# Values products moved into the row steps, their use one step later, and the weight product formed at the start

**Profile.** One profiled execution on the slowest core, in us unless ns is written; L12 is line 12 of the kernel. 1 busy time (PEld: TensorE's weight loads), 2 busy tenths in 40 slices (PEclk: granted clock), 3 DMA queues, 4 the chain that ended last, 5 costly groups with the idle time before them and its releaser, 6 DMA issues.

```text
span 1663.0 us, 30424 instructions; the slowest of 8 cores (1640.4 to 1663.0 us)
## 1 busy us (share of the span) xinstructions
PE 1475.2 (89%) x7386; PEld 672.1 (40%) x7386; DVE 1202.6 (72%) x2381; ACT 998.9 (60%) x1588; POOL 605.6 (36%) x1030
## 2 busy tenths in 40 slices
PE   4998878878888888677999999999999999999996
PEld 1443433333334443332344444444444444444442
DVE  1414776665766677588888888888888898888853
ACT  0023555544565555587676777777777768767742
POOL 5000111110111111366555555555555556544411
PEclk9998999898998999799999999999999999999998
DMA  9712667774454567521002102102021121101020
GB/s 173 120 51 76 233 215 256 243 225 175 175 195 172 179 209 234 127 65 33 1 27 58 52 26 71 39 27 84 27 68 42 43 67 39 39 26 52 26 90 38
DMA packets 82591, 170.35 MB, mean 102 GB/s; under 512 B 39120, under 2 KB 39408, under 8 KB 82416
## 3 DMA queue, kind: packets, MB, share of 16 engines
q1 hardware_dynamic: 67120, 128.54, 24.4%
q0 software_dynamic: 15296, 39.87, 9.6%
HBM read 141.11 MB, written 41.96 MB: 110 GB/s over the span
## 4 chain that ended last, share of the span: by engine, by line
PE 57%; DVE 13%; issue 11%; DMA 7%; ACT 7%; POOL 3%; DVEq 1%; SPq 1%; ACTq 0%; POOLq 0%
PE bank L671 22%; PE bank L634 19%; PE bank L451 7%; DMA STA<-w1t 3%; PE bank L487 3%; PE bank L509 2%; POOL F_y L1378 2%; DVE F_y L954 2%; PE bank L550 2%; ACT F_z L1215 2%; PE bank L463 2%; DMA STA<-w2t 1%; ACT F_g L1227 1%; DVE misc L839 1%; DMA s_xln<-XS 1%
## 5 line engine op out<-in xcount | busy, mean ns | idle before, releaser
L634 PE MATMUL bank<-F_xq,W1q 128*128 128x512 bf16 (+1 forms) x2048 | 497.3, 387 | 2.0 <-DVE F_hs L945 2.0
L671 PE MATMUL bank<-W2q,F_g 128*128 128x512 fp8e4 x2048 | 478.3, 379 | 5.0 <-ACT F_g L1236 5.0
L1378 POOL TENSOR_TENSOR F_y<-F_y,F_z 128x512 f32<-128x512 f32 (+1 forms) x256 | 346.9, 1355 | 289.1 <-ACT F_z L1215 288.3
L634 PEld LDWEIGHTS bank<-F_xq,W1q 128*128 128x128 fp8e4 x2048 | 200.6, 99 | 248.7 <-issue 25.6
L671 PEld LDWEIGHTS bank<-W2q,F_g 128*128 128x128 bf16 x2048 | 200.4, 98 | 249.0 <-issue 9.9
L1207 ACT ACTIVATE F_y<-F_hs,cols 128x512 f32<-128x512 f32 x256 | 184.7, 721 | 191.9 <-DVE F_hs L945 178.2
L945 DVE TENSOR_TENSOR F_hs<-bank,F_m 128x512 f32<-128x512 f32 (+1 forms) x256 | 175.9, 687 | 99.7 <-PE bank L634 82.9
L1227 ACT ACTIVATE F_g<-F_y,cols 128x512 bf16<-128x512 f32 x256 | 184.3, 720 | 27.7 <-DVE F_y L954 26.6
L954 DVE SCALAR_TENSOR_TENSOR F_y<-F_hs,cols,F_y 128x512 f32<-128x512 f32 (+1 forms) x256 | 192.7, 753 | 1.7 <-POOL F_y L1378 1.7
L1029 DVE TENSOR_TENSOR F_u<-F_g,F_sbc 128x512 int8<-128x512 bf16 x256 | 191.9, 754 | 1.5 <-ACT F_sbc L1243 1.5
L1236 ACT CAST F_g<-F_u 128x512 bf16<-128x512 int8 x256 | 154.8, 605 | 46.6 <-DVE F_u L1029 46.1
(11 more groups left out here) (126 smaller groups left out, 1491.5 us busy)
## 6 DMA issues: line engine op xcount, KB each, us to landing
STA<-w1t SPq DMA_DIRECT2D x64, 512.0 KB, 6.2
STA<-w2t SPq DMA_DIRECT2D x48, 512.0 KB, 6.0
XS<-x SPq DMA_DIRECT2D x32, 512.0 KB, 4.5
s_xln<-XS POOLq DMA_DIRECT2D x32, 512.0 KB, 4.5
F_xt<-s_xln SPq DMA_DIRECT2D x32, 512.0 KB, 4.0
out<-F_xt SPq DMA_DIRECT2D x32, 512.0 KB, 2.6
XT<-xt POOLq DMA_DIRECT2D x32, 256.0 KB, 13.5
s_xqT<-XQG POOLq DMA_DIRECT2D x32, 256.0 KB, 3.4
```

Source lines behind the costliest of these rows:

```text
L634: mm = pe.matmul(out=B[4 + (n + 2) % 3][:, 0:w], lhsT=W1q[:, e8, s * 128:(s + 1) * 128], rhs=F_xq[c % 2][:, e8, 0:w], start=(e8 == 0), sto ...
L671: mm = pe.matmul(out=B[2 * (j % 2) + h][:], lhsT=F_g[:, grow(c, cs), t * 128:(t + 1) * 128], rhs=W2q[:, cs, h * 512:(h + 1) * 512], start= ...
L1378: pool.tensor_tensor(out=y, in0=y, in1=F_z[n % 2][:, a:512], op=ALU.add).then_inc(tap0_done, 1)
```

**Starting point.**

| | us |
|---|---|
| median of 3 runs (lowest, highest) | 1665.46 (1655.86, 1814.97) |
| the profiled execution | 1664.57 |
| its span, slowest core | 1663.0 |
| the eight cores' spans | 1640.4 to 1663.0, clock 0.961 to 0.971 |
| TensorE matmuls busy | 1475.2 (89%) |
| VectorE busy | 1202.6 (72%) |
| ScalarE busy | 998.9 (60%) |
| GpSimd busy | 605.6 (36%) |

**Task.**

```python
q = X Wq^T + bq; k = X Wk^T + bk; v = X Wv^T + bv
scores = q k^T / 32, masked where key > query
attn = softmax(scores, axis=-2)        # over the queries of one key
x = layernorm(X + attn v)
# feed-forward, both products with 8-bit tokens and ternary weights
h = bit_linear(x, w1); h = depthwise_conv1d(h, conv_w, conv_b); h = silu(h)
x = layernorm(x + bit_linear(h, w2))
```

**Patch.**

- GpSimd's queue loads WkB and WqB first, slice by slice, then XT, then WvT. Each pair of slices has its own semaphore.
- TensorE begins with G. Eight groups at a time accumulate in the eight banks, the slice loop outside, so that a slice's 8 matmuls run when it lands; the other eight groups follow. Then come the bias products, the first U block and `scores(0)`.
- The value products of the first sequence move into the steps: `v_product(I)` in step I for all rows (in step 1 also row 0), where before only rows 16 to 31 had been there, one step earlier. They use banks 6 and 7.
- `values(I-1)` runs in step I, so there is a step 32. With it residual, normalisation, quantisation, transposes, the stores and the loads of X each come one step later. In step 16 `values(15)` goes ahead of `v_product(16)`.
- ScalarE evicts both U products ahead of the exponentials. `weight_sums`, `weight_means` and `spread_means` go ahead of `row_bias(16)`.

The diff, with unchanged lines cut:

```diff
@@ -220,7 +220,7 @@
     cols_in = signal("cols_in"); bvb_in = signal("bvb_in")
-    wv_in = signals("wv_in", ECH); wqk_in = signal("wqk_in"); xtile_in = signals("xtile_in", NT)
+    wv_in = signal("wv_in"); wqk_in = signals("wqk_in", ECH); xtile_in = signals("xtile_in", NT)
     bhi_done = signal("bhi_done"); blo_done = signal("blo_done")
@@ -373,8 +373,8 @@
                 load_weights(4 * I + k)
-            if 1 <= I < NR - 1:
-                load_x(I + 1)
+            if I >= 2:
+                load_x(I)
 
@@ -434,21 +434,16 @@
         def v_product(g):
-            b, t = divmod(g, NT)
-            if b == 0:
-                pe.wait_ge(xtile_in[t], 16)
+            t = g % NT
             for h in range(2):
-                if b:
-                    bk = 6 + h
-                elif g >= 2:
-                    bk = 2 * (g % 2) + h
-                    pe.wait_ge(v_done, 2 * (g - 2) + h + 1)
+                if g == 1:
+                    pe.wait_ge(v_done, h + 1)
                 else:
-                    bk = 2 * (g % 2) + h
+                    pe.wait_ge(u_done, min(2 * max(g, 1) + 9 + h, 64))
+                if g == 0 and h == 0:
+                    pe.wait_ge(wv_in, 16 * ECH)
                 for e8 in range(ECH):
-                    if g == 0 and h == 0:
-                        pe.wait_ge(wv_in[e8], 16)
-                    mm = pe.matmul(out=B[bk][:], lhsT=XT[:, t, e8, :],
+                    mm = pe.matmul(out=B[6 + h][:], lhsT=XT[:, t, e8, :],
                                    rhs=WvT[:, e8, h * 512:(h + 1) * 512],
@@ -456,9 +451,9 @@
             b, g = divmod(gg, 4)
-            if b and f == 0:
+            if f == 0:
                 for t in range(4 * g, 4 * g + 4):
-                    pe.wait_ge(xtile_in[t], 32)
+                    pe.wait_ge(xtile_in[t], 16 * (b + 1))
             for e8 in range(ECH):
@@ -479,9 +474,9 @@
             pe.wait_ge(u_done, 8 * (g // 4 + 1))
-            if g == NT:
+            if t == 0:
                 for i in range(NT):
-                    pe.wait_ge(xtile_in[i], 32)
+                    pe.wait_ge(xtile_in[i], 16 * (g // NT + 1))
             for ci, (a, n) in enumerate(chunks):
@@ -501,7 +496,7 @@
                     pe.wait_ge(xres_done, 2 * (g - 1) + h + 1)
-                if g == NT + 8 and h == 1:
+                if g == NT + 7 and h == 1:
                     pe.wait_ge(m1t_done, 1)
@@ -520,20 +515,28 @@
 
-        for g in range(NT):
-            v_product(g)
-        pe.wait_ge(consts_done, 4)
-        pe.wait_ge(ksum_done, 2)
-        pe.matmul(out=B[4][:, 0:1], lhsT=full127[:], rhs=mc(KSUM),
-                  start=True, stop=True).then_inc(kap_mm, 1)
-        pe.wait_ge(wqk_in, 16 * 16)
+        for r in range(2):
+            for hc in range(ECH):
+                if r == 0:
+                    pe.wait_ge(wqk_in[hc], 32)
+                for m in range(8):
+                    a, h = divmod(8 * r + m, 2)
+                    if r and hc == 0:
+                        pe.wait_ge(g_act if m % 2 else g_dve, m // 2 + 1)
+                    mm = pe.matmul(out=B[m][:],
+                                   lhsT=WkB[:, hc, a * 128:(a + 1) * 128],
+                                   rhs=WqB[:, hc, h * 512:(h + 1) * 512],
+                                   start=(hc == 0), stop=(hc == ECH - 1))
+                    if hc == ECH - 1:
+                        mm.then_inc(g_mm, 1)
         pe.wait_ge(blo_done, 2)
-        pe.wait_ge(v_done, 2 * NT)
+        pe.wait_ge(g_dve, 5)
         for f in range(ECH):
...
                           rhs=bk2[:, hc, :], start=(hc == 0), stop=(hc == ECH - 1))
+        pe.wait_ge(g_act, 5)
         for f in range(ECH):
@@ -541,17 +544,11 @@
         mm.then_inc(cw_mm, 1)
-        pe.wait_ge(kap_done, 1)
-        for n in range(16):
-            a, h = divmod(n, 2)
-            if n >= 4:
-                pe.wait_ge(g_act if n % 2 else g_dve, n // 2 - 1)
-            for hc in range(ECH):
-                mm = pe.matmul(out=B[4 + n % 4][:],
-                               lhsT=WkB[:, hc, a * 128:(a + 1) * 128],
-                               rhs=WqB[:, hc, h * 512:(h + 1) * 512],
-                               start=(hc == 0), stop=(hc == ECH - 1))
-            mm.then_inc(g_mm, 1)
+        pe.wait_ge(consts_done, 4)
+        pe.wait_ge(ksum_done, 2)
+        pe.wait_ge(g_dve, 6)
+        pe.matmul(out=B[2][:, 0:1], lhsT=full127[:], rhs=mc(KSUM),
+                  start=True, stop=True).then_inc(kap_mm, 1)
         pe.wait_ge(g_dve, 8)
@@ -559,54 +556,53 @@
         pe.wait_ge(wlo_done, 1)
+        pe.wait_ge(kap_done, 1)
         pe.wait_ge(u_done, 8)
...
         scores(0)
-        for I in range(NR):
+        for I in range(NR + 1):
             if I < NR - 4:
-                if I >= 3:
-                    pe.wait_ge(xqstg_done, I - 2)
-                if I >= 16:
-                    pe.wait_ge(v_done, 2 * (I - 15))
+                if I >= 4:
+                    pe.wait_ge(xqstg_done, I - 3)
+                if I >= 2:
+                    pe.wait_ge(v_done, 2 * I)
                 u_product(2 * I + 8)
+                if I == NT:
+                    pe.wait_ge(wsum_done, 1)
+                    pe.wait_ge(xres_done, 2 * (NT - 1))
+                    pe.matmul(out=B[5][0:1, 0:2], lhsT=onescol[:], rhs=wsum[:],
+                              start=True, stop=True).then_inc(wsum_mm, 1)
+                    pe.wait_ge(rw_done, 1)
+                    pe.matmul(out=B[5][:, 0:4], lhsT=ones1[:], rhs=mw[:],
+                              start=True, stop=True).then_inc(mwb_mm, 1)
                 pe.wait_ge(r_done, I + 1)
                 u_product(2 * I + 9)
-            if 15 <= I < NR - 1:
-                if I < NR - 4:
-                    pe.wait_ge(u_done, 2 * I + 10)
+            elif I < NR:
+                pe.wait_ge(xqstg_done, I - 3)
+                pe.wait_ge(r_done, I + 1)
+            if I == NT:
+                pe.wait_ge(mwb_done, 1)
+                values(I - 1)
+            if I == 1:
+                v_product(0)
+            if 1 <= I < NR:
+                v_product(I)
+            if I >= 3:
+                pe.wait_ge(v_done, min(2 * I + 1, 2 * NR))
+                if I == NR:
+                    pe.wait_ge(xqstg_done, NR - 3)
+                xq_transposes(I - 3, X6)
+            if I == NT + 8:
+                pe.wait_ge(xres_done, 2 * (I - 1))
+                turn_maxima(0, B[5])
+            if I >= 1 and I != NT:
+                values(I - 1)
+            if I < NR - 1:
+                if I:
+                    pe.wait_ge(v_done, 2 * I + 2)
                 else:
-                    pe.wait_ge(xqstg_done, I - 2)
-                    pe.wait_ge(r_done, I + 1)
-                pe.wait_ge(xtile_in[I - 15], 32)
-                v_product(I + 1)
-            if I == NT:
-                pe.wait_ge(wsum_done, 1)
-                pe.wait_ge(xres_done, 2 * NT)
-                pe.matmul(out=B[5][0:1, 0:2], lhsT=onescol[:], rhs=wsum[:],
-                          start=True, stop=True).then_inc(wsum_mm, 1)
-            if I >= 2:
-                if 15 <= I < NR - 1:
-                    pe.wait_ge(v_done, 2 * (I + 1) + 1)
-                elif I < NR - 4:
-                    pe.wait_ge(u_done, 2 * I + 9)
-                else:
-                    pe.wait_ge(xqstg_done, I - 2)
-                xq_transposes(I - 2, X6)
-            if I == NT:
-                pe.wait_ge(rw_done, 1)
-                pe.matmul(out=B[5][:, 0:4], lhsT=ones1[:], rhs=mw[:],
-                          start=True, stop=True).then_inc(mwb_mm, 1)
-                pe.wait_ge(mwb_done, 1)
-            if I == NT + 8:
-                pe.wait_ge(xres_done, 2 * I)
-                turn_maxima(0, B[5])
-            values(I)
-            if I < NR - 1:
-                if 15 <= I:
-                    pe.wait_ge(v_done, 2 * (I + 1) + 2)
-                else:
-                    pe.wait_ge(u_done, 2 * I + 10)
+                    pe.wait_ge(u_done, 10)
                 pe.wait_ge(r_done, I + 1)
@@ -726,17 +722,14 @@
                 dve.wait_ge(v_mm, 2 * g + h + 1)
-                bk = 6 + h if b else 2 * (g % 2) + h
                 dve.tensor_tensor(out=v_tile(g)[:, h * 512:(h + 1) * 512],
-                                  in0=B[bk][:], in1=BVB[:, h * 512:(h + 1) * 512],
+                                  in0=B[6 + h][:], in1=BVB[:, h * 512:(h + 1) * 512],
                                   op=ALU.add).then_inc(v_done, 1)
 
-        dve.wait_ge(bvb_in, 16)
-        for g in range(NT):
-            v_add(g)
-        dve.wait_ge(kap_mm, 1)
-        dve.tensor_scalar(out=mc(KAP), in0=B[4][:, 0:1], scalar1=1.0 / 127.0,
-                          scalar2=None, op0=ALU.mult).then_inc(kap_done, 1)
+        for n in range(0, 16, 2):
+            dve.wait_ge(g_mm, n + 1)
+            dve.tensor_copy(out=GM[:, n // 2, 0:512], in_=B[n % 8][:]
+                            ).then_inc(g_dve, 1)
```

(102 more changed lines are left out.)

**Forecast.** It took TensorE as 89% busy but uneven, with a two-step loop, not an engine, bounding the first sequence. Terms -58.1 - 1.8 + 3.9 + 1.5 - 31.4 - 2.2 + 6.3 = -81.8 took 1664.6 to 1583; own range 1570 to 1600.

**Outcome.** The kernel now needs 4.7% less time.

The median is 1581.72 us (four runs, 1579.77 to 1584.79) against 1661.92 in the runs of the kernel before made beside them (four, 1655.86 to 1814.97): a ratio of 0.9531, interval 0.9490 to 0.9572. The profiled execution took 1580.81 with a span of 1579.2 (core 2). The forecast was 1583.

What follows compares the result with a forecast made beforehand.

Steps and rivals of the forecast that it cites:

- The start: Everything up to the first scores: V's 57.57 us leave and G's slices load first, minus 58.1.
- U's first block took 15.4: At the start: U's first block takes 15.4 to the first scores as before, putting them at 73.7 with 0.3 of waits.
- Steps 0 to 3: First three steps: 14.3, 18.4 and 15.5, together 48.2 against 50.05, minus 1.8.
- Steps 3 to 15: First sequence: V mostly fills TensorE's idle time, 15.6 a step, 187.2 against 183.31, plus 3.9.
- paid in full: Rival for the first sequence: transfers and TensorE's longer list don't mesh, 18.7 a step, total 1620; chance 0.15.
- 15.25 (nothing is lost): Lower bound for steps 3 to 15: the step stays at the existing loop's 15.25.
- The transfer loop: First sequence: normalise, store, load of X, weight tiles, reductions to next normalisation, a loop over two steps, 15.25 a step.
- Steps 15 to 17: Between the sequences: step 15 takes 22.0, step 16 25.1 with the weight means' round trips, together 47.1, plus 1.5.
- Steps 17 to 28: Second sequence: TensorE's wait of 2.6 a step goes, 15.3 a step, 168.3 against 199.70, minus 31.4.
- VectorE [...] works [...] 14.3 a step, so it is late next: Second sequence: VectorE, less waits of 27.6 and 15.2, works 14.3 a step; a microsecond for meshing makes 15.3.
- The joint: Mark 31 to the first feed-forward product: the token load stands behind the last load of X, 23.5 against 17.2, plus 6.3.
- Hides behind that: At the joint: step 32 ends at about mark + 18.6, covered by the 23.5 to the first product.

Runs made afterwards that it cites:

- e8: Changed kernel with TensorE's 16 waits for the XT tiles moved from ahead of the first scores to ahead of the seventh U product; 1584.29 us, ratio 0.9560.
- e1b: Changed kernel with the first sequence's value products, their additions and the order of weight transfers back at the start, second run; 1640.88 us, ratio 0.9892.
- e6: Changed kernel with VectorE's addition to V ahead of the step's first weight tile in the first sequence; 1596.17 us, ratio 0.9617.
- e5: Changed kernel with only half the columns of weight tiles 4 to 63 transferred, so the output differs; 1579.48 us, ratio 0.9534.
- e10: Changed kernel with the two small VectorE operations that release bank 7 moved ahead of the residual's statistics; 1574.24 us, ratio 0.9489.
- e11: Changed kernel with ScalarE's second eviction of U again between the second and third exponential, steps 2 to 27; 1615.84 us, ratio 0.9752.
- e7: Changed kernel with the first load of quantised tokens ahead of the last load of X in SyncE's queue; 1582.77 us, ratio 0.9540.

**Why the prediction came out as it did.**

**The start** (58.1 forecast, 55.7 to the first scores, 54.4 to mark 0). G's last slice began at 35.74, the second round at 38.44, the bias products at 52.21: the forecast had the slice in at 35.5, the round at 40.0 and the bias products at 54.7, so up to here it went 2.5 better. The share per core that the Trainium skill states (HBM Reference, Specifications), about 358 GB/s, by which 26 was estimated, is not met here: the last slice was whole at 35.6. The sum by rows was the nearer one. U's first block, said to take 15.4 with the key bias, took 55.96 to 74.13, and 1.98 of issue time followed. The window shows a clock of 0.84 there, where the block before ran at 1.00: it starts behind 3.7 of products with one or two columns. Before, it was G that stood behind them, with a clock of 0.59 from 86.17 to 90, and the block behind G. Two cores of the same execution have the clock at 1.00 and take 13.97 for the block, as before; the other six take 15.3 to 16.9. The step that failed is "U's first block took 15.4", mis-sized by 4.7, some 2.9 of it the clock and the rest that idle time; e8 shows that 0.8 of the latter goes with the place of 16 waits. The scores themselves took 8.44 where the earlier trace rows had 7.07, which is the miss between the scores and mark 0.

**Steps 0 to 3**, 2.8 too few. Each of the three was longer than forecast (15.4, 18.6 and 17.1 against 14.3, 18.4 and 15.5); e1b, which has no V in these steps, takes 15.3, 16.2 and 17.1, so the first and the third miss are not V's. What they are is open.

**Steps 3 to 15** (15.6 forecast, 15.0 on the slowest core; the mean of all eight went from 14.79 to 14.87). The direction of the argument held: V went into idle time, and the rival "paid in full" fell (e1b). The step that failed is the lower bound: "15.25 (nothing is lost)". The transfer loop was read on one core; the cores of the kernel before ran from 14.25 to 15.33, and e1b with the same loop makes 14.3 to 14.9. What paces most of the steps now is the loop of TensorE and VectorE (e6, 1.0 a step by order alone); late weight tiles add to it on some cores (e5, e10). "I cost them at nothing", of the additions' waits, was nearly right where they stand (`PE bank L513 <- DVE V L725: 6.9, 8, 2.0` over the twelve steps): moved ahead of a tile they would have been worse.

**Steps 15 to 17**, 1.6 too few, but step 15 took 27.0 where 22.0 were forecast, and step 16 21.7 where it was 25.1: misses of +5.0 and -3.4. The prediction put the round trips for the weight means into step 16; VectorE takes them ahead of `row_bias(16)`, so they fall before mark 16. It waits there for TensorE's product of the sums, which stands behind `scores(16)` and a U product: `338.03 0.15 DVE L877 TENSOR_SCALAR mw<-bank 1x2 f32<-1x2 f32 x1 [7.32 <-PE bank L574]`. Another 1.03 is a wait of `scores(16)` for XT's tile 15. The prediction called that reload free already; it is issued at 322.85. TensorE had read the tile for V by 320.9, but GpSimd came to it only behind the store of a quantised row (322.15), for which it waited for ScalarE.

**Steps 17 to 28** (15.3 forecast, 14.97 on all eight cores). The gain came where it was said, and e11 shows through what more than half of it comes: ScalarE's two evictions ahead of the exponentials, 1.7 of the 3.2 a step. TensorE also has two matmuls of `values` fewer between two marks (0.4); what they and the rest of the change give of the other 1.5 no run took apart. But the step that failed is "VectorE [...] works [...] 14.3 a step, so it is late next", with a microsecond for meshing. VectorE's busy time was 133.6 / 11 = 12.1 a step already in the earlier trace rows, and 12.0 after; the 14.3 counted its other idle time as work. TensorE was busy 14.0, and the two alternate in one loop. The prediction was near by luck: 14.3 plus a guess of 1 happens to be near 5.4 + 9.4. It would have missed what e10 found: that a change of order by two small operations gives 7 us. "VectorE nearly without idle time" did not come true.

**The joint** (+6.3 forecast; mark 31 to the end of the span took 999.5 before and 1005.9 after, +6.4). The size is right and the mechanism only in part. (The prediction's own terms make 8.3 + 14.8 = 23.1 against 16.87, or 6.2; it wrote 23.5 and 17.2.) The load of X was issued at mark + 10.1, not 8.3, and the token load took 12.6 to the product, not 14.8. More than that, e7 took the token load away as a limit and the end did not move, though X, 3.2 later there, took its place. Timeline after mark 31 (573.26), the same columns:

```profile
583.32 0.33 SPq L353 DMA_DIRECT2D XS<-x  x1
583.90 5.52 SPq L393 DMA_DIRECT2D F_xq<-s_xqT  x4
...
584.85 7.07 PE L504 MATMUL bank<-XT,A_P 128*128 128x512 bf16 x32
...
596.38 0.15 POOL L1347 MEMSET F_hs<- 128x1 f32 x3
596.53 0.35 PE L624 MATMUL bank<-xq,W1q 128*128 128x1 bf16 x8 [4.62 <-DMA F_xq<-s_xqT]
```

Step 32 ends at mark + 18.6 with `values(31)`, and the residual, row 31's statistics and GpSimd's row scalars follow it, so GpSimd comes to its first feed-forward work at mark + 23.1 (12.9 before). "Hides behind that" was wrong: values one step later means an extra step's tail here, about as long as the token load's delay. So both would probably have to go; that is argued, as no run has the tokens early and X in time.

**What to carry to other kernels.**

Where two engines hand each other banks, look for a loop through both and add up its parts on each; neither busy share shows it, and the longest waits on it may be one microsecond each. Inside such a loop order is worth as much as work: put the operations that release the other engine first and those that nobody waits for beside the other engine's part (7 us from two tiny operations, -14 us from one tile on the wrong side, 34 us from one eviction). A bound that is read on one core should be read on all eight before it is used as a floor.
